# Casts of tail weights in DRAM placed beside the routing, and eight experts cast ahead in place of six

## The diff under test

The 33 casts of the tail's weights are issued during the routing, three after each step "R" from step 1 on (11 steps). Eight experts, every seventh, are cast ahead instead of six, so there are 96 expert pieces instead of 72 and 129 in all instead of 105; they are issued beside the shared experts, still three after each pair of "UP" units, but two after each "DN" unit.

```diff
-PRE = [8, 16, 24, 32, 40, 48]
+PRE = [7, 14, 21, 28, 35, 42, 49, 56]
...
                         else:
                             other_rows(loaded)
                         loaded += 1
+                    if i:
+                        cast = cast_until(min(cast + 3, NTW))
                 elif what == "FB":
...
                         cast = cast_until(min(cast + 3, len(pieces)))
                 elif what == "DN":
                     g.wait_ge(S("dn_pe"), i + 1)
-                    cast = cast_until(min(cast + 1, len(pieces)))
+                    cast = cast_until(min(cast + 2, len(pieces)))
```

## The program it belongs to

```python
def reference(x, ...):                      # x: (8, 2048, 1024), one batch row per core
    xn = _layernorm(x, axis=-1)
    return x + _L0_attn_ref(xn, ...) + _L0_ffn_ref(xn, ...)

def _L0_attn_ref(x, ...):
    xn = rmsnorm(x, norm_w)
    v = silu(xn @ v_w.T + v_b)
    mx = silu(s6(xn, xproj_w, dt_w, dt_b, A_log, D_p))   # scan over 2048 tokens, 16 states
    base = mx @ mx_w.T + mx_b                            # the last part begins here
    u, zr, hx = jnp.split(base, [D, D + ZDIM + D], axis=-1)
    ...
    h = silu(hx + h * r @ h_w.T + h_b)
    return residual + u * (h - residual)

def _L0_ffn_ref(hidden_states, ...):        # T = 16384, H = 1024, E = 64, I = 512, Is = 2048
    gu = x @ shared_gate_up_w
    shared = _silu(gu[:, :Is]) * gu[:, Is:] @ shared_down_w
    shared = shared * jax.nn.sigmoid(x @ shared_gate_w)
    logits = x @ gate_w
    w, idx = jax.lax.top_k(softmax(logits), 8)
    ...
    pos = ...                               # place of a token in its expert, over all 8 batch rows
    slot = jnp.minimum(pos, CAPACITY)       # CAPACITY = 512
    buf = jnp.zeros((E, CAPACITY + 1, H), x.dtype).at[e_flat, slot].set(x[tok])
    gu_e = jnp.einsum('ech,ehf->ecf', buf, expert_gate_up_w)
    act = _silu(gu_e[..., :I]) * gu_e[..., I:]
    out_e = jnp.einsum('eci,eih->ech', act, expert_down_w)
    ...                                     # weighted sum of each token's 8 experts
```

## Baseline

| | |
|---|---|
| time, median of 3 runs | 3031.89 us (3023.74 to 3040.61) |
| profiled execution, its own time | 3031.89 us |
| its span, slowest core (core 1) | 3030.1 us |
| spans of cores 0 to 7 | 3005.0, 3030.1, 2940.0, 2952.1, 2950.4, 3000.6, 2977.9, 3017.0 us |
| granted clock of cores 0 to 7 | 0.843, 0.837, 0.717, 0.718, 0.719, 0.713, 0.708, 0.711 |
| PE, DVE, ACT, POOL busy on core 1 | 69%, 72%, 58%, 30% |
| DMA queue of GpSimd (q0), core 1 | 335.29 MB, 61.7% of 16 engines' span |

### Its profile

How to read it: one execution, slowest core, us unless ns; L and a number is a source line. 1 busy time by engine, 2 the same in 40 slices (tenths; PEclk the granted TensorE clock), 3 DMA queues, 4 the chain that set the end, 5 groups by cost and what they waited for, 6 DMA issues and landing times. The chain is left out here.

```text
span 3030.1 us, 37373 instructions; the slowest of 8 cores (2940.0 to 3030.1 us)
## 1 busy us (share of the span) xinstructions
PE 2087.8 (69%) x14014; PEld 1217.9 (40%) x14077; DVE 2193.9 (72%) x3108; ACT 1750.7 (58%) x2253; POOL 915.3 (30%) x761
## 2 busy tenths in 40 slices
PE   2526667897777466676656767655766663699997
PEld 2313323443334344454434545434554442244443
DVE  4538855776697599898978988868888984446443
ACT  3737721223327577887867878867877773224321
POOL 0014411112124323333333434333332312734223
PEclk8757879999888788888877877877887876799999
DMA  8480279979947989999989899998999997565534
GB/s 209 185 208 19 77 169 131 122 140 127 125 104 158 204 195 188 197 209 193 213 207 190 199 192 190 209 214 174 204 196 192 192 197 236 164 183 170 165 120 126
DMA packets 175142, 522.27 MB, mean 172 GB/s; under 512 B 39674, under 2 KB 44410, under 8 KB 155746
## 3 DMA queue, kind: packets, MB, share of 16 engines
q0 software_dynamic: 80384, 335.29, 61.7%
q1 hardware_dynamic: 84786, 166.77, 16.3%
q10 hardware_dynamic: 9792, 17.83, 1.8%
HBM read 727.08 MB, written 144.97 MB: 288 GB/s over the span
## 5 line engine op out<-in xcount | busy, mean ns | idle before, releaser
L1101 PE MATMUL sco<-ar 128*128 128x0 bf16 (+1 forms) x4096 | 588.9, 308 | 219.6 <-DMA ar<-egu_w 161.8
L1101 PEld LDWEIGHTS sco<-ar 128*128 128x128 bf16 x4096 | 445.6, 111 | 323.4 <-issue 162.5
L734 POOL DMA_INDIRECT ar<-xn_own_d,ar x256 | 478.1, 1868 | 102.7 <-issue 62.7
L1116 PE MATMUL pb<-ar 128*128 128x0 bf16 (+1 forms) x2048 | 348.1, 304 | 61.9 <-ACT ar L1184 39.0
L839 DVE TENSOR_TENSOR ar<-ar 128x1024 f32<-128x1024 f32 x256 | 308.8, 1206 | 86.8 <-ACT ar L773 86.0
L1184 ACT CAST ar<-pb 128x512 bf16<-128x512 f32 x512 | 282.7, 601 | 103.4 <-PE pb L1116 97.6
L781 ACT ACTIVATE ar<-ar,s_expA 128x1024 f32<-128x1024 f32 x256 | 282.1, 1144 | 102.0 <-DMA ar<-L_d 80.5
L856 DVE TENSOR_TENSOR ar<-ar 128x1024 f32<-128x1024 f32 x256 | 312.4, 1220 | 0.5
L864 DVE TENSOR_TENSOR ar<-ar 128x1024 f32<-128x1024 f32 x256 | 312.7, 1222 | 0.0
L765 PE MATMUL pb<-ar,s_sel 96*128 96x512 bf16 x256 | 110.2, 430 | 288.2 <-ACT ar L773 271.3
L852 DVE TENSOR_TENSOR_SCAN ar<-ar,s_cry 128x1024 f32<-128x1024 f32 x128 | 300.5, 2348 | 0.2
(11 more groups left out here) (223 smaller groups left out, 3150.6 us busy)
## 6 DMA issues: line engine op xcount, KB each, us to landing
ar<-egu_w POOLq DMA_DIRECT2D x58, 2048.0 KB, 19.5
out_all<-ar SPq DMA_DIRECT2D x256, 256.0 KB, 16.4
ar<-edown_w POOLq DMA_DIRECT2D x58, 1024.0 KB, 12.9
ar<-sgu_w POOLq DMA_DIRECT2D x32, 512.0 KB, 12.3
egu_bf<-egu_w POOLq DMA_DIRECT2D x48, 256.0 KB, 14.8
ar<-egu_bf POOLq DMA_DIRECT2D x6, 2048.0 KB, 16.0
ar<-tw_bf ACTq DMA_DIRECT2D x36, 256.0 KB, 2.9
tw_bf<-tail_w POOLq DMA_DIRECT2D x33, 256.0 KB, 15.8
```

Source lines behind the costliest of these rows:

```text
L734: g.indirect_dma_start(s_braw[ex % 2][:, sb, :], None, xn_own_d, IndirectOffsetOnAxis(s_gtT[:, gc:gc + 1], 0), bounds_check=last, oob_is_e ...
L1101: mm = t.matmul(out, s_wg[ex % 2][:, h, m * 512 + ic * 128:m * 512 + (ic + 1) * 128], rows, start=(h == 0), stop=(h == 7))
L1116: mm = t.matmul(out, s_eact[e % 2][:, i, ic * 128:(ic + 1) * 128], cols, start=(i == 0), stop=(i == 3))
```

## Expected

The slowest core sets the time, with DMA bounding the shared stage and expert loop. Core 7: 3017 + 40 - 22 = 3035 us; core 1: 3030 + 22 - 22 = 3030 us; with spread 3038 us, range 3000 to 3080.

## Timing with the edit

New time over old: 1.0159, so slower.

The changed kernel took 3086.51 us (median of 12 runs, 3060.65 to 3145.0), the kernel before 3039.8 us (median of 12). The ratio is 1.0159, with a 95% interval of 1.0119 to 1.0199: slower, by about 47 us. The profiled execution of the changed kernel took 3072.28 us, its slowest core 3070.4 us.

A forecast was written before the change was run, and what follows sets the result against it.

The forecast's parts named there:

- The delay of the routing: Routing: 33 tail casts, 68 us, cannot all hide; delay 40 us on core 7, about 22 us on core 1.
- The gain of 12 us in the shared stage: Shared experts: the last five of 32 pairs become free of casts; at 2.5 us a wait, about 12 us back.
- The gain of 10 us in the expert loop: Expert loop: cast experts land sooner than f32 ones; two more are worth at most 18 us, 10 us taken.

## Review

### Why the prediction was wrong

The prediction was 3038 us, within a range of 3000 to 3080: a delay of the routing, against a gain in the shared stage and one in the expert loop that were to repay it in full on core 1 and by half on core 7. The measured median was 3086.51 us, 1.6% above the kernel before. The delay came and neither gain did.

**The main cause of the measured outcome is the two more experts, not the moved tail casts.** With the tail casts moved alone the kernel took 0.9991 of the time before (0.9934 to 1.0048); with the eight experts alone, all casts beside the shared experts, 1.0123 (1.0003 to 1.0242); both together 1.0159 (1.0119 to 1.0199). The tail casts are the 33 casts of the last part's weights, which the change issues beside the routing. On a second chip, by lowest times, the tail casts alone cost 18 us of the 54 us that the whole change cost. The traces say it more sharply: on core 7 the loop's last load was issued at 2460.1 us in the kernel before, at 2454.0 to 2461.5 us in the three traces with only the tail casts moved, at 2512.1 us with only the eight experts, and at 2505.1 and 2515.2 us with both. With both, but the eight at the old six places and at 56 and 60, it was issued at 2492.4 and 2492.7 us: so of some 50 us, about 32 come with two more cast experts even at the old places, and the rest with the new places. Moving the tail casts delays the routing and shortens the shared stage (set against the kernel before, by 21 and 39 us on core 1 and 56 and 37 us on core 7 in the first trace of it, by 17 and 30 us and 37 and 34 us in the second). The two more experts fill this room again with 24 casts (with the tail casts moved in both, the shared stage of core 7 took 463.8 us with six experts and 502.6 us with eight at the old places, on one chip) and bring no gain that shows in the loop.

- **The delay of the routing: right in kind, and on core 7 in size.** Forecast were 22 us on core 1 and 40 us on core 7; measured 15.6 and 39.9 us. That the second agrees so closely is luck: the 40 us was a judgement of how much of 68 us would not hide, and the routing of core 7 ended at 504.7 to 528.4 us in the seven traces with moved casts, against 465.9 to 472.3 us in the three without. On core 7, with a DMA share of 0.72 before, the casts brought 71 us of DMA time, near the 68 us that 33 casts at 2.1 us had been put at, and 31 us of it hid. Spreading the casts one to a gather, in place of bursts of three, moved the end of the routing by only 2 and 4 us, so the burst is unlikely to be what delayed it, though the casts also began 36 us earlier there. Core 1, with a DMA share of only 0.54, waited longer for gathered rows too (ScalarE 59.9 us in place of 40.4, VectorE 52.5 in place of 40.5); why casts delay the gathers there is left open.

- **The gain of 12 us in the shared stage: wrong; the stage got 4.7 us longer on core 1 and 0.3 us on core 7.** The forecast counted the pairs of "UP" units (gate and up projections) that become free of casts. The step that failed is that it left out the "DN" units (down projections), where the change puts two casts in place of one. A pair free of casts did take 7.1 us in place of some 10.5 us, but the second half of the stage, with what follows it, became only 7.9 us shorter on core 1 and 11.8 us on core 7. And the loads before and after the eight first "DN" units moved from 70.7 to 82.1 us apart on core 1 and from 69.8 to 80.6 us on core 7, as VectorE waited 19.5 instead of 8.0 us on core 1, and 24.5 instead of 6.3 us on core 7, for the stores that free its output buffers. Those are stores on another engine's queue, which take longer when more casts are under way: between 610 and 760 us on core 1 their median time to landing rose from 6.9 to 8.5 us. Cores 1 and 7 of all the traces bear this out. With one cast after a "DN" unit the stretch took 66.5 to 70.8 us and the waits for stores were 5.2 to 13.1 us, ten times of ten; with two casts it took 79.2 to 83.8 us with waits of 16.1 to 43.2 us, nine times of ten, and the one time that the waits stayed at 7.5 us the stretch stayed at 70.5 us. With the 33 tail casts gone and none added, the stage shrank from 498 to 459 and 462 us: about 1.1 us for each cast removed.

- **The gain of 10 us in the expert loop: wrong; the loop got 9.7 us longer on core 1 and 14.9 us on core 7.** That a cast expert lands sooner was right (11.2 + 7.0 us where an f32 one needs 20.6 + 13.6). The step that failed was to turn this into time wherever such an expert stands: the forecast counted cast experts and left their places out. One of the old six, expert 24, stood where the scan changes phase and loads 4 MB of new inputs; every seventh leaves an f32 load there. From the load of expert 25 to that of 26 it was 36.0 to 44.4 us in the kernel before, and 50.4 to 54.8 us in two traces of the changed one; over all traces of cores 1 and 7 it was 36.0 to 46.6 us with expert 24 cast and 49.6 to 54.8 us without. With expert 21 cast in place of 24 in the kernel before, and nothing else changed, this step went to 49.6 and 51.8 us, and VectorE's longest wait at the new phase on core 7 from 7.8 to 29.7 us. With the eight experts at the old places plus 56 and 60 it was back at 39.5 and 40.8 us, and the lowest time was 12 us below that of the changed kernel on the same chip, less than executions differ among themselves. The places explain this step.

  Other old places were worth more than the new ones too: a cast expert shortens the step behind its own. On core 7 the step of expert 41 (from its load to the next expert's) took 20.4 to 23.7 us in the seven traces with expert 40 cast and 27.6 to 28.9 us in the three without, that of 49 took 18.7 to 21.1 us with 48 cast and 24.6 to 26.8 us without, while the steps behind two of the new places, 22 and 43, were the same either way. Expert 56, which is cast in both sets of eight, brought some 4 us in its next step (21.8 us for 25.3 to 26.9). Why two experts added to the old six win so little (a loop of 1484.0 us on core 7 with eight at the old places, 1486.2 us with six, on the same chip) is not settled: the traces agree with the scan setting the loop's pace, VectorE being busy 1340 of 1596 us, but no run removed the scan.

- **The rest.** Core 1 took 10.3 us more in the last part, with the same code; in another execution of the changed kernel it took 3 us less than before, so nothing is read into it.

- **Two cores were near the end together.** Core 7 ended 13 us before core 1 in the kernel before; the routing cost it more and it caught up: 3069.6 against 3070.4 us. On a chip where core 7 ended 27 to 80 us before core 1, its loss could show little in the time of the slowest core: the kernel with eight experts at the old places took 1.0006 of the time before there, while on another chip its lowest time was 1.4% above. Even on the first of these the two more experts cost core 1 some 27 us (a median of 3050 us, where it had 3024 us with the tail casts moved alone); the kernel before, at 3042 us, was already 18 us slower than that.

### What to carry to other kernels

Work moved off a crowded stage is a gain only while the room stays empty: account for what leaves, what comes in, and what each place along the stage (here the units that also store) can bear. A cheaper transfer is worth its saving where something waits for it, so look for the step of a loop at which another stream (here the inputs of a new scan phase) meets it, and put the cheap one there before adding more. Where cores do unequal work and the slowest counts, do the sum for each core, by stage.

### What the runs showed that was not expected

- The chip matters to which core ends last: the kernel before had core 1 at 3023 to 3063 us and core 7 at 2971 to 3012 us on one chip, but 2984.8 and 2993.3 us in the lowest execution on another.
- Where a cheaper load pays in the loop depends on its place: 12 us in the step behind expert 24, on average over core 7's traces, some 5 us in those behind 40, 48 and 56, and nothing behind 21 and 42.
- The price of a 128x1024 cast in DRAM depends on where it stands: of its DMA time, estimated at 2.1 us, 0.9 to 1.2 us came back when 33 were taken from the shared stage (30 to 40 us), 1.3 to 1.6 us were lost when 24 were added to it again, two in place of one after each "DN" unit (30 and 39 us), and 0.5 to 1.2 us were lost beside the routing of the changed kernel (15.6 us on core 1, 39.9 us on core 7, for 33).
